# Cross-attention values without their bias, norm rows spread sooner, wide key sums and a halved last product

## The edit

The bias of the cross-attention values is no longer added to the values. It arrives as one column for each group of 128 channels instead of as a row, and is added to the divided output as it is split into high and low parts, one channel group at a time. For this the output of the attention is laid out like the projection's channels, so `xo` is loaded as the other weights are. Two rows (gamma, beta) are spread instead of three, after 24 warming products instead of 15, with none behind them, and VectorE copies them after the splits of the first keys. The sums over keys take four matmuls of 448 columns in a step instead of sixteen of 112 and go to a bank of their own; the values' products follow them. Pieces of the second row's values and a transpose move in TensorE's order. The second row's last product is made in two halves of 256 columns, each with its addition and its store.

```diff
@@ -43,7 +43,7 @@
...
 WORK = 6400
-WARM = 15
+WARM = 24
@@ -56,6 +56,8 @@
...
+OUTPUTS = [(0, slice(0, D)), (1, slice(0, HC)), (1, slice(HC, D))]
+
...
@@ -152,11 +154,10 @@
...
         gamma, beta = gamma_beta[0:T, 0:D], gamma_beta[0:T, D:2 * D]
-        bv = sb("bv", [KP, D])
         bo = sb("bo", [1, D])
...
         eps, minus_half = sb("eps", [P, NB]), sb("minus_half", [P, NB])
-        bq, bk = sb("bq", [P, KC]), sb("bk", [P, KC])
+        bq, bk, bv = sb("bq", [P, KC]), sb("bk", [P, KC]), sb("bv", [P, KC])
         mask, maskf, bound = sb("mask", [KP, NB * KT], I32), sb("maskf", [KP, NB * KT]), sb("bound", [KP, NB * KT])
...
@@ -233,7 +234,7 @@
...
                         sp.dma_start(raw, src).then_inc(slot_in[SLOT[name], part], 16)
-                    elif name in ("wo", "xo"):
+                    elif name == "wo":
@@ -254,6 +255,7 @@
...
                 sp.dma_start(dst, dram[name]).then_inc(s["small_in"], 16)
+            sp.dma_start(bv[:], dram["bv"].rearrange("o (c p) -> p (o c)", p=P), allow_slow_non_contiguous=True).then_inc(s["small_in"], 16)
             sp.dma_start(rs[:], dram["rs"].to_broadcast([P, 1])).then_inc(s["small_in"], 16)
@@ -290,10 +292,10 @@
...
                 load(f"g{n}")
-            for j in range(NB):
-                sp.wait_ge(s["out_ready"], j + 1)
-                sp.dma_start(dram["out"][j], x[:, j]).then_inc(s["out_done"], 16)
-            sp.wait_ge(s["out_done"], 16 * NB)
+            for n, (j, part) in enumerate(OUTPUTS):
+                sp.wait_ge(s["out_ready"], n + 1)
+                sp.dma_start(dram["out"][j][:, part], x[:, j, part]).then_inc(s["out_done"], 16)
+            sp.wait_ge(s["out_done"], 16 * len(OUTPUTS))
...
@@ -487,26 +489,27 @@
...
                 pe.wait_ge(s["cv_done"], s_ + 1)
+
                 for h in range(HQ):
-                    out = out_bank(j, h // 2)
                     pe.wait_ge(s["clip_done"], HQ * s_ + h + 1)
-                    for sums in range(2):
-                        at = (2 * sums + h % 2) * T
-                        for mt in range(KC):
-                            head = mt * HQ + h
-                            w = ones[:, 0:DH] if sums else v2[j][0:KP, kt, head * DH:(head + 1) * DH]
-                            last = pe.matmul(out[DH * mt:DH * (mt + 1), at:at + T], w, e2[:, s_ % 2, h, mt * T:(mt + 1) * T],
-                                             start=kt == 0 and at == 0, stop=kt == KT - 1, skip_group_check=True)
-                    if h % 2:
-                        last.then_inc(s["cav_ready"], 1)
+                    last = pe.matmul(out_bank(j, 1)[DH * h:DH * (h + 1), 0:QT], ones[:, 0:DH],
+                                     e2[:, s_ % 2, h], start=kt == 0, stop=kt == KT - 1, skip_group_check=True)
+                last.then_inc(s["cz_ready"], 1)
+                for mt in range(KC):
+                    for h in range(HQ):
+                        head = mt * HQ + h
+                        last = pe.matmul(out_bank(j, 0)[DH * h:DH * (h + 1), mt * T:(mt + 1) * T],
+                                         v2[j][0:KP, kt, head * DH:(head + 1) * DH], e2[:, s_ % 2, h, mt * T:(mt + 1) * T],
+                                         start=kt == 0 and mt == 0, stop=kt == KT - 1, skip_group_check=True)
+                last.then_inc(s["cav_ready"], 1)
             def cross_output(j):
-                w, out = weight("xo"), out_bank(j, 0)[0:T, :]
-                pe.wait_ge(s["on_done"], 2 * j + 1)
+                w, out = weight("xo"), out_bank(j, 1)[0:T, :]
+                pe.wait_ge(s["rz_done"], 2 * j + 2)
                 pe.wait_ge(s["bo_in"], 16)
...
                 for c in range(KC):
-                    pe.wait_ge(s["cot_lo"], 2 * j + c // 2 + 1)
+                    pe.wait_ge(s["cot_lo"], KC * j + c + 1)
                     split_ready("xo", c // 2)
@@ -568,19 +571,30 @@
...
+            def down_halves(quad):
+
+                pe.wait_ge(s["hid_lo_done"], KC + QUADS.index(quad) + 1)
+                for half, out in enumerate((bank[7], bank[5])):
+                    for f in range(4 * quad, 4 * quad + 4):
+                        group, t = f // 8, f % 8
+                        at = group * 2 * D + t % 2 * D + half * HC
+                        last = three_pass(pe, out[0:T, 0:HC], [hid_all[:, 1, 0, f], hid_all[:, 1, 1, f]],
+                                          [part[:, at:at + HC] for part in slots[SLOT[f"g{t // 2}"]]], f == 0, f == 4 * QUADS[-1] + 3)
+                    if quad == QUADS[-1]:
+                        last.then_inc(s["y3_ready"], 1)
+
...
-            pe.wait_ge(s["row_in"], 48)
-            for n, rows_ in enumerate((KP, T, T)):
-                pe.matmul(bank[4 + n][0:rows_, :], ones[0:1, 0:rows_], wide_rows[:, n], start=True, stop=True).then_inc(s["spread"], 1)
-            unread(bank[7], WARM // 3)
+            pe.wait_ge(s["row_in"], 32)
+            for n in range(2):
+                pe.matmul(bank[4 + n][0:T, :], ones[0:1, 0:T], wide_rows[:, n], start=True, stop=True).then_inc(s["spread"], 1)
             pe.wait_ge(s["padded"], 2 * NB)
...
-            pe.wait_ge(s["wide_done"], 3)
+            pe.wait_ge(s["wide_done"], 2)
             for kt in range(KT):
@@ -634,35 +648,38 @@
...
             transpose_p(5)
-            context_keys(3, (2,))
+            context_keys(3, (2, 3))
             attend(5)
+            second_values(0, (0,))
             transpose_p(6)
-            context_keys(3, (3,))
+            second_values(0, (1,))
             transpose_x(1, 0, bank[4])
...
             transpose_p(7)
-            second_values(0, (0, 1))
+            second_values(0, (2, 3))
+            second_values(1, (0,))
             attend(7)
-            second_values(0, (2, 3))
+            second_values(1, (1,))
             fold_outputs(1)
...
             turn_queries(0, bank[4])
-            second_values(1, (0, 1))
+            second_values(1, (2,))
             pe.wait_ge(s["pt_done"], UNITS)
...
                 cross_scores(s_)
-                if s_ == 2:
+                if s_ == 1:
+                    pe.wait_ge(s["cv_done"], KT + 1)
+                    transpose_x(1, 1, bank[6])
+                elif s_ == 2:
                     turn_queries(1, bank[7])
...
                 if s_ == 0:
-                    second_values(1, (2, 3))
-                    pe.wait_ge(s["cv_done"], KT + 1)
-                    transpose_x(1, 1, bank[6])
+                    second_values(1, (3,))
                 elif s_ == 1:
...
@@ -706,7 +723,7 @@
...
             for quad in QUADS:
-                down(1, quad)
+                down_halves(quad)
@@ -762,14 +779,17 @@
...
                 if s_ >= 2:
-                    act.wait_ge(s["cav_ready"], 2 * (s_ - 1))
+                    act.wait_ge(s["cav_ready"], s_ - 1)
                 for h in range(HQ):
...
                 act.wait_ge(s["on_done"], 2 * j + p + 1)
-                act.activation(xt[0][:, 2 * p:2 * p + 2, j * T:(j + 1) * T], on[:, p], ACT.Copy).then_inc(s["cot_hi"], 1)
+
+                for i in range(2):
+                    c = 2 * p + i
+                    act.activation(xt[0][:, c, j * T:(j + 1) * T], on[:, p, i], ACT.Identity, bias=bv[:, c:c + 1]).then_inc(s["cot_hi"], 1)
@@ -805,13 +825,13 @@
...
-            for n, name in enumerate(("bv", "gamma", "beta")):
+            for n, name in enumerate(("gamma", "beta")):
                 act.dma_start(wide_rows[:, n], dram[name]).then_inc(s["row_in"], 16)
...
             split_hi("xv")
-            act.wait_ge(s["small_in"], 64)
+            act.wait_ge(s["small_in"], 80)
             for mt in range(KC):
...
@@ -913,7 +933,7 @@
...
                 dve.wait_ge(s["cv_ready"], n * KT + kt + 1)
-                dve.tensor_tensor(v2[n][0:KP, kt], src[0:KP, :], bv[:], ALU.add).then_inc(s["cv_done"], 1)
+                dve.tensor_copy(v2[n][0:KP, kt], src[0:KP, :]).then_inc(s["cv_done"], 1)
@@ -953,20 +973,22 @@
...
             def cross_out(j, p):
-                dve.wait_ge(s["cav_ready"], 2 * KT * (j + 1) - 1 + p)
+                part = slice(2 * p * T, 2 * (p + 1) * T)
+                dve.wait_ge(s["cz_ready"], KT * (j + 1))
                 if j:
-                    dve.wait_ge(s["cot_lo"], p + 1)
-                parts = out_bank(j, p)[:, 0:QT].rearrange("p (s h t) -> p s h t", s=2, h=2)
-                dve.reciprocal(rz[:, p], parts[:, 1]).then_inc(s["rz_done"], 1)
+                    dve.wait_ge(s["cot_lo"], 2 * p + 2)
+                dve.reciprocal(rz[:, p].rearrange("p h t -> p (h t)"), out_bank(j, 1)[:, part]).then_inc(s["rz_done"], 1)
                 dve.wait_ge(s["rz_done"], 2 * j + p + 1)
-                dve.tensor_tensor(on[:, p], parts[:, 0], rz[:, p], ALU.mult).then_inc(s["on_done"], 1)
+                dve.wait_ge(s["cav_ready"], KT * (j + 1))
+                dve.tensor_tensor(on[:, p].rearrange("p h t -> p (h t)"), out_bank(j, 0)[:, part], rz[:, p].rearrange("p h t -> p (h t)"),
```

(59 more changed lines are left out.)

## The computation

```python
def attn(x):                                   # 16 heads of 32
    q, k, v = heads(x @ Wq.T), heads(x @ Wk.T), heads(x @ Wv.T)
    s = einsum('bhqr,bhkr->bhqk', q @ Wdown, k @ Wdown) / sqrt(32)
    return merge(softmax(s) @ (v @ Wdown) @ Wup) @ Wo.T

def xattn(x, ctx, mask):
    q, k, v = heads(x @ Wq.T + bq), heads(ctx @ Wk.T + bk), heads(ctx @ Wv.T + bv)
    s = clip(q @ k.T / sqrt(32), -50, 50)
    s = clip(where(mask == 0, -10000, s), -50, 50)      # mask == 0: masked out
    p = softmax(s); p = p / (p.sum(-1) + 1e-8)
    delta = clip(residual_scale, 0, 0.3) * (merge(p @ v) @ Wo.T + bo)
    return layernorm(delta) * gamma + beta

def ffn(x):
    return fwht(silu(x @ W1.T) * (x @ W3.T)) @ W2.T

x = x + attn(layernorm(x))
x = x + xattn(layernorm(x), ctx_2048, mask)
x = x + ffn(layernorm(x))
```

## The kernel as it stood

| what | value |
|---|---|
| median of 3 runs | 211.85 us (211.84 to 214.12) |
| the profiled execution | 210.45 us, its slowest core's span 208.4 us |
| spans of the 8 cores | 204.0 to 208.4 us |
| TensorE busy | 194.9 us, 94% |
| VectorE busy | 138.2 us, 66% |
| ScalarE busy | 97.4 us, 47% |
| mean granted TensorE clock of core 0 | 0.983 (0.981 to 1.000 over the cores) |
| chain that ended last | TensorE 70%, VectorE 16%, ScalarE 5% |

### One profiled run, no edit

How to read it: one execution, slowest core, us unless ns; L and a number is a source line. 1 busy time by engine, 2 the same in 40 slices (tenths; PEclk the granted TensorE clock), 3 DMA queues, 4 the chain that set the end, 5 groups by cost and what they waited for, 6 DMA issues and landing times.

```text
span 208.4 us, 4251 instructions; the slowest of 8 cores (204.0 to 208.4 us)
## 1 busy us (share of the span) xinstructions
PE 194.9 (94%) x1746; PEld 163.6 (78%) x1746; DVE 138.2 (66%) x254; ACT 97.4 (47%) x210; POOL 19.7 (9%) x43
## 2 busy tenths in 40 slices
PE   8999999998999789899699999977999999999993
PEld 8699789966877557677586786977999989977671
DVE  0677178437568766897676774889868749998501
ACT  2635082568678536557260029548433422932200
POOL 1002000003303600520000200210000000000000
PEclk9969999999999999999889999999999999999999
DMA  5998992079920230506000470600343650000101
GB/s 97 328 254 263 357 270 59 3 192 222 309 89 0 70 134 6 198 0 204 3 3 3 153 253 0 203 0 5 91 169 149 200 201 3 0 0 0 45 2 44
DMA packets 9645, 23.88 MB, mean 115 GB/s; under 512 B 2006, under 2 KB 3286, under 8 KB 9626
## 3 DMA queue, kind: packets, MB, share of 16 engines
q1 hardware_dynamic: 9620, 23.60, 37.6%
q10 hardware_dynamic: 6, 0.01, 0.0%
HBM read 23.15 MB, written 0.46 MB: 113 GB/s over the span
## 4 chain that ended last, share of the span: by engine, by line
PE 70%; DVE 16%; ACT 5%; issue 4%; POOL 2%; POOLq 0%; DVEq 0%
PE bank L91 16%; PE bank L93 15%; PE bank L92 15%; PE bank L498 5%; PE bank L359 4%; DVE slot_lo L896 4%; PE bank L482 3%; ACT slot_hi L717 2%; DVE fly L1042 2%; DVE fly L1041 2%; PE bank L455 2%; PE bank L553 1%; PE bank L577 1%; PE bank L557 1%; ACT xt_hi L721 1%
## 5 line engine op out<-in xcount | busy, mean ns | idle before, releaser
L896 DVE TENSOR_TENSOR slot_lo<-raw,slot_hi 128x1024 fp32r<-128x1024 f32 (+3 forms) x48 | 51.7, 1105 | 19.5 <-ACT slot_hi L717 19.5
L717 ACT ACTIVATE slot_hi<-raw 128x1024 fp32r<-128x1024 f32 (+3 forms) x48 | 44.3, 966 | 9.2 <-DMA raw<-in_xv 4.9
L91 PE MATMUL bank<-slot_hi,xt_hi 128*112 128x256 f32 (+1 forms) x96 | 32.9, 342 | 0.3 <-DVE xt_lo L911 0.3
L93 PE MATMUL bank<-slot_hi,xt_lo 128*112 128x256 f32 (+1 forms) x96 | 30.5, 317 | 0.0
L92 PE MATMUL bank<-slot_lo,xt_hi 128*112 128x256 f32 (+1 forms) x96 | 30.4, 317 | 0.0
L91 PE MATMUL bank<-xt_hi,slot_hi 128*128 128x224 f32 x96 | 27.5, 286 | 0.1
L92 PE MATMUL bank<-xt_lo,slot_hi 128*128 128x224 f32 x96 | 26.3, 274 | 0.0
L93 PE MATMUL bank<-xt_hi,slot_lo 128*128 128x224 f32 x96 | 26.3, 274 | 0.0
L91 PE MATMUL bank<-slot_hi 128*128 128x376 f32 (+1 forms) x56 | 22.3, 398 | 0.0
L92 PE MATMUL bank<-slot_lo,slot_hi 128*128 128x376 f32 (+1 forms) x56 | 20.7, 370 | 0.0
L93 PE MATMUL bank<-slot_hi,slot_lo 128*128 128x376 f32 (+1 forms) x56 | 20.5, 366 | 0.0
(11 more groups left out here) (117 smaller groups left out, 337.4 us busy)
## 6 DMA issues: line engine op xcount, KB each, us to landing
raw<-in_f SPq DMA_DIRECT2D x16, 512.0 KB, 4.9
raw<-in_g SPq DMA_DIRECT2D x8, 512.0 KB, 4.3
raw<-in_xk SPq DMA_DIRECT2D x4, 256.0 KB, 6.2
raw<-in_xv SPq DMA_DIRECT2D x2, 512.0 KB, 8.4
raw<-in_wq SPq DMA_DIRECT2D x2, 512.0 KB, 7.2
raw<-in_wk SPq DMA_DIRECT2D x2, 512.0 KB, 7.2
raw<-in_wv SPq DMA_DIRECT2D x2, 512.0 KB, 9.0
raw<-in_wo SPq DMA_DIRECT2D x8, 128.0 KB, 8.2
```

The source lines that it names most:

```text
L91: pe.matmul(out, w[0], m[0], start=start, stop=False, skip_group_check=skip)
L93: return pe.matmul(out, w[1], m[0], start=False, stop=stop, skip_group_check=skip)
L717: act.activation(hi, raw, ACT.Copy).then_inc(slot_hi[SLOT[name]], 1)
L896: dve.tensor_tensor(lo, raw, f32(hi), ALU.subtract).then_inc(slot_lo[SLOT[name]], 1)
```

## Expected

The prediction took TensorE, busy 94% of the span, to bound the kernel. Its gains summed as 0.8 + 1.2 + 0.9 + 0.1 + 0.3 = 3.3 us, so 208.6 us, range 205.5 to 211.5 us.

## On the chip

The kernel now needs 3.3% less time.

| | before | changed |
|---|---|---|
| runs | 211.84 to 214.12 us, median 212.2 | 205.27 and 205.69 us |
| ratio to before | 1 | 0.9666 (95% interval 0.9563 to 0.9769) |
| span of the slowest core in the profiled execution | 208.4 us | 203.3 us |
| spans of all cores there | 204.0 to 208.4 us | 200.7 to 203.3 us |
| time of the profiled execution | 210.45 us | 205.69 us |

The change saves 3.3% (2.3 to 4.4%), about 7 us. In its three other runs two or four cores had a clock of 0.815 to 0.867 over the whole run, which puts the median of all five at 219.93 us; runs of that kind are left out here and in the experiments.

The account below looks back on a forecast made before the run.

Parts of the forecast that it names:

- TensorE is idle ... behind chains through GpSimd and VectorE: Middle of the kernel: TensorE idles 2.7 us of 45 to 80 and 2.0 us of 80 to 100, behind those engines.
- The moved products: Middle of the kernel: products of the second row's values move into TensorE's waits, counted as a gain of 0.9 us.
- The sums in 448 columns: Sums over keys in cross-attention: the wider matmuls stream as many columns, counted at 0.1 us.
- The opening: Start of the kernel, warming and spreading records ahead of the keys: the largest term, 0.8 plus 1.2 us.
- an earlier start of the keys: Opening: with 48 warming and four spreading records the key products begin 0.8 us sooner.
- 1.2 us for the clock: Opening: 3.4 us at half speed cost 1.7 us, of which 1.2 was counted as gained; whether the clock still falls was open.
- fewer one-row products: Opening: fewer of them stand ahead, so the clock might not fall; left open, within the 1.2 us counted.
- The end: Last addition (0.69 us) and its store halve, against slightly more weight loading: a gain of 0.3 us.
- The bias column and the small copies: Column's 512 four-byte pieces, queued ahead of weights, may eat some gain; four smaller copies and subtractions replacing two of each: nothing.
- The way to a slower kernel: Bias pieces delay opening weights, clock still falls, moved products delay ScalarE's scores: 213 us; slower by over 2% had 0.04.

## Review

### Why the prediction was wrong

**Outcome.** Forecast were 208.6 us and a range of 205.5 to 211.5 us. The changed kernel took 205.27 and 205.69 us; by the ratio it takes 3.3% less than before, which is 204.8 us from the 211.85 us. The direction was right, the gain of 3.3 us was half of the measured 7.

**Main cause of the outcome.** It is a wait that the prediction had no term for. In the third attend step of cross-attention (TensorE's products of a third group of keys with the values and with ones) TensorE stood still on all eight cores, 1.16 to 2.66 us, without any semaphore to wait for, and on two cores the granted clock then fell to half. A 16 KB block of its instructions came behind the packets of a 1 MB weight load. With that load alone moved away in the kernel before, the stall went on all cores and the time fell by 1.8% (1.1 to 2.5%, 3.7 us). In the changed kernel four cores had no stall and the others 0.67 to 1.38 us; with the load moved there too the stalls went and it gained another 0.6 us. So an estimate from these two runs gives the stall 3.1 us (3.7 less 0.6) of the 6.7 us between the medians. In the traces the second cause is the clock in the opening, which fell on five of eight cores before and on none after.

**"TensorE is idle ... behind chains through GpSimd and VectorE": the step that failed.** Of the 2.0 us idle between 80 and 100 us, 1.3 belonged to the stall, whose 2.15 us run on to 100.81 us, and its releaser read "issue", not GpSimd or VectorE. The chain of waits that was at hand showed it as its longest idle piece, and the clock that fell behind it had no term either. The stage with the stall, from the first scores to the first output product, brought 2.6 us (25.23 to 22.62 us), though its work takes as long as before: without the stall it is 21.65 us in the kernel before with the load moved, and 21.88 us in the changed one on a core without stall. So 3.6 of the 25.23 us were the stall and the clock behind it.

**The moved products, counted at 0.9 us.** From the first query product to the first scores the slowest cores gained 0.6 us (53.65 to 53.05 us), five of the eight 1.0 us (to 52.7 us). The changed kernel also does a quarter of one group's value products more ahead of the first scores, some 0.7 us, and that quarter less behind them, where nothing is saved by it: 21.88 against 21.65 us. Both stages together, without stall, gain 0.8 us on most cores and 0.3 on the slowest. The size was about right.

**The sums in 448 columns, counted at 0.1 us.** Right for their own time: 1.67 us for sums and values of a step before, 1.66 after. But the change alters how many instructions stand ahead of the place where the next block is needed. Where a core stood still, it did so 14.9 us behind its first scores before the change and 17.1 to 17.2 us behind them after it. The block itself still starts near the end of the weight's packets on all eight cores (behind at least 79% of its bytes before, at 95.2 to 99.5 us, and at least 90% after, at 94.1 to 97.2 us); it is needed later, and on four cores late enough. Twelve matmuls fewer in each step would push that place later in the work. That this is what the wide sums do was only argued: with the narrow sums put back the kernel took 6.7 us more, but because they wrote the same 32 partitions in a row (1.84 instead of 0.89 us in a step), and its stalls were 0.49, 0.38 and 0.06 us on three cores. What is shown is that small differences in the program decide: the kernel before with the warming alone changed has the block at 92.8 us, ahead of the weight, no stall at that place, and is 2.3% (1.8 to 2.8%) faster, while with four tiny matmuls more and nothing else seven cores still stall and it is 0.4% slower.

The Trainium skill, "Runtime: NRT & Kernel Launch", section "Instruction fetch mechanics", says that each sequencer fetches its program ahead in 16 KiB blocks over a DMA queue of its own, and that crossing a block costs little because it is mostly hidden. The trace agrees on the size (14 transfers of 0.23 MB together, 16 KB each). On the cost the measurement decides: it was hidden in most places, and cost 1.16 to 2.66 us where a weight load ran at the same time.

**The opening, counted at 0.8 us for an earlier start of the keys and 1.2 us for the clock.** About right for the slowest core: the first query product came 1.5 us sooner (30.11 to 28.59 us). The key products began 0.3 us sooner on those cores (10.98 to 10.70 us), so that part was too large; the clock gave the rest, as counted: from the first key product to the first query product the slowest cores took 19.1 us before and 17.9 after. Where the clock had not fallen before, a core took 17.9 us as well (core 4, 9.33 to 27.24 us), and its first query product came no sooner after the change (27.80 us); on the two other such cores it came 0.7 and 0.9 us later. So the opening was worth little but the clock. That fewer one-row products (the spreads of a row over the partitions) would keep it up was half right: two spreads behind the old warming leave four falls of eight cores, three behind the new one also four, and two behind the new one none; over both of its runs the changed kernel has a mean clock under 0.995 in one of sixteen cases (cores times runs). With the old warming put back the changed kernel took 206.4 instead of 205.5 us.

The Trainium skill, "TensorE: Matmul & The Clock Gate", Part 1, says that the slow clock is the default and that activity of the array releases it. The trace agrees: the first 30 warming records of the kernel before take 0.198 us each, the last 18 of the changed kernel's 48 about 0.1.

**The end, counted at 0.3 us.** Right: 82.79 to 82.35 us from the second output product to the end. The addition takes 0.42 instead of 0.69 us and the store of half a row is shorter, while the products in halves give back 0.3 us (79.37 to 79.66 us from the second output product to the last record).

**The bias column and the small copies.** Counted as nothing, at best, and so it is: the stage with the divisions of the second row lasts 16.69 instead of 16.62 us. Whether the column's pieces hold up the weights of the opening was not tried.

**The way to a slower kernel, 213 us.** It asked that the clock still falls in the opening; in the trace it did so on no core.

### What to carry to other kernels

A TensorE gap that the profile calls "issue" in the middle of a run of small matmuls is not to be put down to the engines around it: look in the DMA view for a block of instructions just ahead of it, and for a weight load that holds it up. If that load is not needed soon, ask for it later; here this one line gave 3.7 us. A change that adds or drops instructions moves such places, so a gain or a loss can come from a stage whose work it left alone. Before the work of a part is credited with it, compare the stage with and without the stall.

### What the runs showed of the hardware

- Where a block of instructions came late, TensorE went on 2.2 to 2.5 us after the start of its transfer and 1.3 to 1.6 us after its end, on all eight cores before the change and on the four after it (core 0 before: 98.35 to 99.29 us, and on at 100.81; core 1 after: 97.16 to 98.08, and on at 99.47). So the block's landing alone does not end the wait.
- The clock did not fall behind every stall: behind 2.15 and 2.14 us it fell, behind 2.66 us on another core it did not.
- On core 0 of the kernel before the profile's clock reads 1.00 in the first 6.9 us, though a warming record there takes 0.198 us, against about 0.1 for the last 18 in the changed kernel. A fall shows in the record, the start at half speed doesn't.
- Matmuls of 32 output partitions that follow each other into the same 32 partitions take turns (29 records in 1.91 us); going round the four groups they overlap (64 records of the same width in 1.67 us).
